# Last phase: GpSimd takes hid's two products before x's three, x's one step later, and TensorE's up product goes ahead of x's transposition

## What was changed

GpSimd now works on x of the pair before (lag 1, the other buffer) in place of the pair of the step. In a step it still issues hid's two products first and x's three behind them. TensorE's up product is issued ahead of x's transposition, and that transposition waits for the products that GpSimd makes in the same step; before, it waited for those of the step before. VectorE's wait before it writes the scales is for the same GpSimd work as before, counted from the shifted event.

```diff
@@ -1693,7 +1693,7 @@
         x_q, h_q = ev("f_x_q", 0, 3), ev("f_h_q", 3, 3)
         both_q = ev("f_both_q", 0, 2, 3)
         magic_h, magic_x = ev("f_magic_h", 3), ev("f_magic_x", 0)
-        x_end, h_sum, h_end = ev("f_x_end", 0, 3), ev("f_h_sum", 4), ev("f_h_end", 4, 2)
+        x_end, h_sum, h_end = ev("f_x_end", 1, 3), ev("f_h_sum", 4), ev("f_h_end", 4, 2)
         xt, xt_c = ev("f_xt", 1), ev("f_xt_c", 1)
         gu, silu = ev("f_gu", 2, 2), ev("f_silu", 2)
         hid_c = ev("f_hid_c", 3)
@@ -1755,16 +1755,17 @@
                     pool.wait_ge(ht.sem, ht.count(s.back(1)))
                     nc.gpsimd.tensor_tensor(in_blocks(hq[:, b, :, :]), h_blocks(q, b ^ 1), each(scale, b ^ 1, 0, HB),
                                             ALU.mult).then_inc(h_end.sem, 1)
-                if lag(s, 0):
-                    pool.wait_ge(magic_x.sem, magic_x.count(s))
-                    nc.gpsimd.tensor_tensor(x_blocks(q, b), x_blocks(t, b), x_blocks(c, b), ALU.add)\
+                if lag(s, 1):
+                    a = b ^ 1
+                    pool.wait_ge(magic_x.sem, magic_x.count(s.back(1)))
+                    nc.gpsimd.tensor_tensor(x_blocks(q, a), x_blocks(t, a), x_blocks(c, a), ALU.add)\
                         .then_inc(x_end.sem, 1)
                     pool.wait_ge(x_end.sem, x_end.count(s, 1))
-                    nc.gpsimd.tensor_tensor(x_blocks(q, b), x_blocks(q, b), x_blocks(c, b), ALU.subtract)\
+                    nc.gpsimd.tensor_tensor(x_blocks(q, a), x_blocks(q, a), x_blocks(c, a), ALU.subtract)\
                         .then_inc(x_end.sem, 1)
                     pool.wait_ge(x_end.sem, x_end.count(s, 2))
-                    pool.wait_ge(xt.sem, xt.count(s.back(1)))
-                    nc.gpsimd.tensor_tensor(in_blocks(xq[:, b, :, :]), x_blocks(q, b), each(scale, b, HB, HB + XB),
+                    pool.wait_ge(xt.sem, xt.count(s.back(2)))
+                    nc.gpsimd.tensor_tensor(in_blocks(xq[:, a, :, :]), x_blocks(q, a), each(scale, a, HB, HB + XB),
                                             ALU.mult).then_inc(x_end.sem, 1)
             pool.wait_ge(M["var_done"], 2)
             nc.gpsimd.tensor_tensor(rstd[:, REST:T, :], M["var0"][:, REST:T, :],
@@ -1797,12 +1798,6 @@
                             mm = pe.matmul(y_ps[:, P * u:P * u + P], hqt[0:f1 - f0, b ^ 1, u, j, :],
                                            w_dn[0:f1 - f0, j, :], start=(j == 0), stop=(j == 2))
                     mm.then_inc(down.sem, 1)
-                if lag(s, 1):
-                    pe.wait_ge(x_end.sem, x_end.count(s.back(1)))
-                    pe.wait_ge(xt_c.sem, xt_c.count(s.back(1)))
-                    for u in range(2):
-                        mm = pe.transpose(t_ps[:, P * u:P * u + P], xq[:, b ^ 1, u, :], ident)
-                    mm.then_inc(xt.sem, 1)
                 if lag(s, 2):
                     pe.wait_ge(both_q.sem, both_q.count(s, 1))
                     if lag(s, 3):
@@ -1810,6 +1805,12 @@
                     for u in range(2):
                         mm = pe.matmul(u_ps[:, u, 0:F], xqt[:, b ^ 1, u, :], w_gu[:, F:2 * F], start=True, stop=True)
                     mm.then_inc(gu.sem, 1)
+                if lag(s, 1):
+                    pe.wait_ge(x_end.sem, x_end.count(s))
+                    pe.wait_ge(xt_c.sem, xt_c.count(s.back(1)))
+                    for u in range(2):
+                        mm = pe.transpose(t_ps[:, P * u:P * u + P], xq[:, b ^ 1, u, :], ident)
+                    mm.then_inc(xt.sem, 1)
             run_steps(pe, (8, NP), LAST, body)
 
         @block.scalar
@@ -1885,7 +1886,7 @@
                     dve.wait_ge(h_q.sem, h_q.count(s, 1))
                     dve.wait_ge(x_q.sem, x_q.count(s, 1))
                     dve.wait_ge(h_end.sem, h_end.count(s.back(1)))
-                    dve.wait_ge(x_end.sem, x_end.count(s.back(2)))
+                    dve.wait_ge(x_end.sem, x_end.count(s.back(1)))
                     v.tensor_scalar(scale[:, b, lo:hi], amax[:, lo:hi], 1.0 / 6.0, 1e-12, ALU.mult, ALU.max)\
                         .then_inc(both_q.sem, 1)
                     dve.wait_ge(both_q.sem, both_q.count(s, 1))
```

## The program it belongs to

```python
def fp4_quant_dequant(x):            # blocks of 16 along the last dim
    scale = jnp.max(jnp.abs(xb), axis=-1, keepdims=True) / 6.0
    scale = jnp.maximum(scale, jnp.float32(1e-12))
    xn = xb / scale
    idx = jnp.searchsorted(_MID, jnp.abs(xn))
    q = _GRID[idx] * jnp.sign(xn) * scale
...
gate = fp4_linear(x, w_gate)         # 128 -> 352
y = fp4_linear(x, w_up)              # 128 -> 352
h = jax.nn.silu(gate) * y            # called hid in the kernel
return fp4_linear(h, w_down)         # 352 -> 128
...
x = x + jnp.tanh(g_ffn[1]) * _L1_ffn_ref(_layernorm(x, axis=-1), ...)
```

## The kernel as it stood

| quantity | value |
|---|---|
| time, median of 3 runs | 1764.48 us |
| the profiled execution: its time / its span | 1767.82 us / 1765.9 us |
| busy over the span: PE / DVE / ACT / POOL | 78% / 79% / 44% / 63% |
| busy in 1640 to 1680 us (40 us): PE / DVE / ACT / POOL | 29.11 / 37.80 / 19.88 / 30.10 us |
| TensorE clock granted in 1640 to 1680 us | 0.91 |
| POOL's share of the chain that ended last | 8% |

### One profiled run, no edit

One profiled execution on the slowest core, in us unless ns is written; L12 is line 12 of the kernel. 1 busy time (PEld: TensorE's weight loads), 2 busy tenths in 40 slices (PEclk: granted clock), 3 DMA queues, 4 the chain that ended last, 5 costly groups with the idle time before them and its releaser, 6 DMA issues. The chain is left out here.

```text
span 1765.9 us, 45940 instructions
## 1 busy us (share of the span) xinstructions
PE 1382.7 (78%) x11754; PEld 964.4 (55%) x11755; DVE 1394.5 (79%) x4523; ACT 782.7 (44%) x1901; POOL 1114.2 (63%) x1227
## 2 busy tenths in 40 slices
PE   3998888888871949999991687878778888577777
PEld 1655555555541547888880354555455555355555
DVE  5689888888865549888885688788788886799996
ACT  1555555455540214555550334444444444455553
POOL 2027777777776753444436777777777772577775
PEclk9999999899995969999995768777877778799998
DMA  5432222222211936777762222222222220000000
GB/s 180 115 131 69 64 67 68 64 67 65 68 53 45 234 101 188 216 218 217 217 195 69 64 65 64 64 62 64 65 62 64 65 62 14 0 18 18 18 16 26
DMA packets 218820, 155.53 MB, mean 88 GB/s; under 512 B 93954, under 2 KB 201860, under 8 KB 217860
## 3 DMA queue, kind: packets, MB, share of 16 engines
q0 software_dynamic: 31744, 65.08, 12.6%
q1 hardware_dynamic: 113268, 44.61, 9.4%
q10 hardware_dynamic: 73744, 45.09, 8.8%
HBM read 87.55 MB, written 67.11 MB: 88 GB/s over the span
## 5 line engine op out<-in xcount | busy, mean ns | idle before, releaser
L404 POOL DMA_INDIRECT rows<-rows_out,slot x384 | 370.5, 965 | 131.7 <-issue 125.0
L387 POOL DMA_INDIRECT rows_in<-to_send,slot x324 | 315.1, 973 | 96.4 <-issue 90.9
L484 PEld LDWEIGHTS pt_ps<-const_sb,probs 128*128 128x128 f32 x1024 | 118.2, 151 | 231.8 <-issue 224.8
L484 PE MATMUL pt_ps<-const_sb,probs 128*128 128x128 f32 x1024 | 179.8, 302 | 68.2 <-ACT probs_t L619 67.2
L1312 POOL DMA_DIRECT2D xin<-rows_in x224 | 122.8, 548 | 161.1 <-issue 150.4
L696 DVE SCALAR_TENSOR_TENSOR x_all<-rows,weights,x_all 128x128 f32 (+1 forms) x384 | 132.9, 346 | 74.9 <-DMA rows<-rows_out,slot 70.2
L649 ACT ACTIVATE probs<-score_ps 128x512 f32<-128x512 f32 x256 | 142.3, 595 | 111.5 <-PE score_ps L461 106.9
L913 DVE TENSOR_REDUCE neg_max<-score_ps 128x8 bf16<-128x512 f32 x256 | 169.2, 683 | 25.0 <-PE score_ps L451 23.4
L451 PE MATMUL score_ps<-k_sb,q_sb 64*64 64x512 f32 x1024 | 177.8, 773 | 0.0
L525 PE MATMUL b_ps<-v_sb,probs_t 128*64 128x18 f32 x4096 | 172.6, 219 | 6.0 <-ACT probs_t L639 0.2
L525 PEld LDWEIGHTS b_ps<-v_sb,probs_t 128*64 128x64 f32 x4096 | 148.1, 145 | 39.4 <-issue 23.9
(11 more groups left out here) (239 smaller groups left out, 3218.9 us busy)
## 6 DMA issues: line engine op xcount, KB each, us to landing
rows_out<-yout ACTq DMA_DIRECT2D x112, 256.0 KB, 2.7
cx<-in_ctx SPq DMA_DIRECT2D x256, 64.0 KB
xin<-rows_in SPq DMA_DIRECT2D x224, 64.0 KB, 2.0
xin<-rows_in POOLq DMA_DIRECT2D x224, 64.0 KB, 2.8
rows<-rows_out,slot POOLq DMA_INDIRECT x384
rows_in<-to_send,slot POOLq DMA_INDIRECT x324, 2.2
x_all<-in_x SPq DMA_DIRECT2D x4, 1024.0 KB, 9.8
rows_in<-zeros ACTq DMA_DIRECT2D x4, 1024.0 KB, 5.8
```

The lines of the kernel that those rows point to most:

```text
L387: pool.indirect_dma_start(M["rows_in"][:, :], bass.IndirectOffsetOnAxis(ap=slot[:, s.k % 4, j:j + 1], axis=0), to_send[:, s.k % 4, :], Non ...
L404: pool.indirect_dma_start(rows[:, s.k % 2, j, :], None, M["rows_out"][:, :], bass.IndirectOffsetOnAxis(ap=slot4[:, s.k % 4, j:j + 1], axis ...
L484: mm = pe.transpose(pt_ps[:, c, :], probs[:, (s.k - 1) % 2, (4 * r + c) * P:(4 * r + c + 1) * P], ident)
```

## Measured

Run time went up by 2.0%.

The kernel after the change takes 1798.64 us (median of 4 runs, 1795.19 to 1801.89), against 1764.7 us before (4 runs, 1762.93 to 1766.97): a ratio of 1.0195, 95% interval 1.0175 to 1.0215, some 34 us slower. The profiled execution took 1801.89 us with a span of 1800.0 us.

A forecast was written before the change was run, and what follows sets the result against it. VectorE's 7.54 us a step was to give way to a closed loop of 8.4 us plus hand-overs, 8.85; about 1.2 us more in 28 steps (34) plus 4 at the end made 38 us: 1802 us, range 1788 to 1815.

The forecast's parts named there:

- The path over x's transposition had a step of slack and has none now: Last phase: TensorE's transposition of x used products one step old; now it waits for the same step's, closing a loop.
- A step's loop adds up to 8.85 us, and a step grows by about 1.2 us in 28 steps: Last phase: sum, GpSimd's five products, transposition, copy and constant take 8.4 us, 8.85 with hand-overs; growth 0.9 to 1.4 us.
- the nine hand-overs: Passages from one instruction to the next in the last phase's loop, estimated at 0.05 us each, raising 8.4 us to 8.85.
- The step after the last x takes about 4 us more: End of the last phase: the step after the last x, 4.4 us before, takes about 4 us more.
- Products of VectorE and GpSimd hold each other up, and without that a step would take 8.4 us: Last phase: x's products now meet VectorE's masking; without hold-ups the loop would be 8.4 us instead of 8.85.
- The up product's place costs nothing: TensorE's program in the last phase: issuing the up product ahead of x's transposition adds no time.
- If the copy came early enough, some 0.8 us a step would be gained, for 1742 us: Strongest opposite case: ScalarE's copy early enough for the constant, GpSimd and VectorE overlap better; faster was given 0.04.
- the removed wait of 1.6 us: GpSimd's wait each step for ScalarE's rounding constant before x's first product, 37.5 us in 23 steps; the change removes it.

## Afterwards

### Why the kernel became slower, and what the prediction had of it

The forecast was a slower kernel at 1802 us (1788 to 1815), 38 us more than before; measured were 1798.6 us, 34 us more.

**The main cause.** GpSimd's five products of a step start behind VectorE's sum t + c for hid. The change lets TensorE's transposition of x wait for the last of these five in the same step; ScalarE copies the transposition out, and only then, because of its program order, makes hid's rounding constant, for which VectorE's next sum waits. That closes a loop of 8.65 us a step where VectorE had set 7.53 us and waited for nothing. VectorE's sum waits 1.37 us in each step for the constant, and did not wait before. With ScalarE's copy moved behind the constants and nothing else altered, the changed kernel took 1752.5 us in place of 1798.6 and the wait was 0.0. This isolates the cause.

That GpSimd, VectorE and ScalarE take their instructions in program order is what the Trainium skill, PSUM — Partial Sum Buffer, section Engine vs sequencer instructions, states of their queues; the trace agrees, with the constant's input ready for about 2.5 us (mask done at 1667.64 us, constant started at 1670.13) behind a copy that waited 5.14 us.

**The path over x's transposition had a step of slack and has none now: right.** A second copy by ScalarE of x's transposition, put ahead of the first, cost nothing in the kernel before (ratio 1.0001, interval 0.9987 to 1.0015) and 8.3 us in the kernel after.

**A step's loop adds up to 8.85 us, and a step grows by about 1.2 us in 28 steps: right in kind, a little large.** It grew by 1.11 us to 8.65. The two figures of the forecast did not quite agree, as 8.85 us would be 1.3 us more than before. Three terms of the sum were mis-sized, and their errors partly cancel, which is luck. x's products were put at 2.66 us together and took 2.38 (0.72, 1.00 and 0.65): the first no longer meets VectorE, the second now does. The last hid product took 1.38, not 1.46. The transposition was put at 0.45 us; from 1560 to 1740 us it took 0.44 us in ten of 21 steps and 0.63 to 0.69 in the other eleven, 0.57 on average. What is then left for the nine hand-overs is 0.5 us, near the estimated 0.45, though they are not alike: 0.16 us between two products of GpSimd, and less than nothing between ScalarE's copy and its constant, which overlap by 0.1.

**The step after the last x takes about 4 us more: right,** 8.43 us against 4.37.

**Products of VectorE and GpSimd hold each other up, and without that a step would take 8.4 us: the hold-up is there, and no run tests the 8.4.** In the changed kernel GpSimd's second product of x took 1.00 us, while the first, of the same shape, took 0.72; taken out of the loop, these 0.28 us would leave 8.4 us, an estimate from the rows. But hold-ups alone do not make the kernel slow. With the copy moved and the loop open, GpSimd's second product of x, VectorE's scaling of x and its mask of x were as long as in the changed kernel (1006 against 1002 ns, 951 against 948, 602 against 603), and a step took 7.14 us. Over VectorE's three instructions that meet GpSimd's they even shrank with the change: the mask of hid, x's scaling and the mask of x took 2.35 us a step before and 2.08 after (0.527, 0.948, 0.603). Before, from 1564.5 to 1738 us:

```profile
L1900 DVE TENSOR_SCALAR f_c<-f_t 128x704 int32<-128x704 int32 x23 | 30.6, 1331 | 0.8
...
L1903 DVE SCALAR_TENSOR_TENSOR f_t<-f_xn,f_inv 128x256 f32<-128x256 f32 x23 | 16.6, 723 | 0.0
...
L1907 DVE TENSOR_SCALAR f_c<-f_t 128x256 int32<-128x256 int32 x23 | 6.8, 294 | 0.8
```

VectorE's own work thus gave 0.27 us a step back, and its new wait took 1.37: net 1.10, nearly all of the step's 1.11.

**The up product's place costs nothing: this step failed.** With TensorE's new order alone, on the kernel before, it took 1785.9 us, 21 us more. The up product waits for VectorE's scaled hid of the same step, and the transposition, now behind it in TensorE's program, inherits that wait: it ends up to 2.42 us after the up product's start, ScalarE's copy is late, and the constant with it. With TensorE's old order and GpSimd's x one step later the kernel took 1793.4 us, 5 us less than with both, a difference at the edge of the noise. In the full change the effect is mostly hidden, since there the transposition still waited for GpSimd when the up product was done in 17 of 21 steps (1560 to 1740 us); so 29 us go with GpSimd's x one step later and some 5 us with the order. The two are not additive (29 and 21 alone, 34 together): the transposition starts at the later of the two, and both delay the same copy.

**If the copy came early enough, some 0.8 us a step would be gained, for 1742 us: the right direction, half its size.** With the copy moved behind the constants a step took 7.14 us, 0.40 less than before, and the kernel 1752.5 us. Of the 0.40 us, 0.27 are VectorE's masks and x's scaling (2.35 to 2.08 us), held up less. VectorE was then busy for 143.96 us of 150, so little more could be gained without taking work from it.

### What to carry to other kernels

When an instruction is made to wait for something a step younger, follow it through every engine's program order, not only through its data: what stands behind the waiting instruction in the queue waits too, and if the producer depends on that, the slack is gone and a loop sets the pace. Add the loop up from the rows and compare it with the busiest engine's work per step; here 8.65 us against 7.53 decided it, while the removed wait of 1.6 us decided nothing. An instruction that may have to wait long is best put behind those in the same queue that others need soon.

### What the runs showed of the hardware

In these traces products of GpSimd and certain instructions of VectorE exclude each other for a whole instruction, and take turns when both have work. VectorE's mask of 128x704 took 0.53 us alone and 1.71 us in a step before the change where GpSimd's product had started just before it:

```profile
1649.48 1.39 POOL L1756 TENSOR_TENSOR f_hq<-f_q,f_scale 128x704 f32<-128x704 f32 x1 [0.16 <-POOL f_q L1752]
1649.54 1.71 DVE L1900 TENSOR_SCALAR f_c<-f_t 128x704 int32<-128x704 int32 x1
```

VectorE's scaling of x, 0.41 us alone, took 0.95 behind GpSimd's second product of x; and that product, 128x256 and 0.72 us alone, took 0.98 when the mask of hid held it up. VectorE's scaling of hid, which reads hid from PSUM, showed nothing of the kind (0.89 us in every kernel). The Trainium skill, SBUF — State Buffer, section Who interferes with whom, names such a pair of ports, held exclusively for the whole instruction, and the instructions with two SBUF inputs or in a two-port mode as those that contend; the traces agree for the scaling of x, which has two SBUF inputs and contends, and for the scaling of hid, which has one and does not. The masks have one SBUF input and contend too; that they ran in a two-port mode is not seen in the traces. What the change did was move these meetings, from the mask of hid to x's scaling and mask.

Neighbouring instructions on ScalarE overlap by 0.1 us when the second has nothing to wait for: a copy booked with 0.38 us added 0.28.

TensorE's clock entered a kernel that TensorE doesn't bound: its transposition took 0.44 us in a stretch with a granted clock of 1.00 and 0.69 us in one of 0.50, and it sat in the loop (the changed kernel; granted clock is the third figure from the end):

```profile
1660.50:1661.00 0.50, 0.44 (x2) 0.21 (x2) 0.45 (x2) 0.00 (x0) 0.00 (x0) 1.00 0.00 0
1669.00:1670.80 1.80, 1.75 (x8) 1.74 (x9) 0.53 (x2) 0.95 (x2) 0.00 (x0) 0.50 0.08 28
```

In windows of the last phase the mean granted clock was 0.89 in the changed kernel, with TensorE busy 69% of the time (118.57 us of 172.30), and 0.98 with ScalarE's copy moved behind the constants, with TensorE busy 75% (112.64 of 150).
